# Banded attention: a new order of work on four engines of one core

### What is the reference?

```python
qkv = shift_token(x) @ wqkv                  # 128 -> 3 x 512: 8 heads of 64
q, k, v = split into heads
q = l2norm(q) * qs;  k = l2norm(k) * ksc     # t / norm(t)
q, k = rotary_xpos(q, k)                     # q*cos*scale + rotate_half(q)*sin*scale
mask = (i < j) | (i > j + 64)                # a query sees at most 64 keys back, own block of 64 and the one before
attn = softmax(where(mask, -big, 8 * q @ k.T))
x = x + (attn @ v).reshape(n, 512) @ wo
```

### Which lines change?

Only the order of calls in the four `sequence` functions changes; no function that computes is touched. On POOL, `scale(n+1,0)` moves ahead of `weigh(n,0)`, and `rotate(n+2,0)` behind `weigh(n,2)`. On PE, `project(n+2,0)` moves ahead of `turn_qk(n+1,0)`. On ACT, `keep_first` moves from the end of its own sequence into the next one, the two copies to `QKT` go ahead of `invert(n+1,1)`, and `invert(n+2,0)` ahead of `copy_values`. On DVE, `refine(n+1,0)` goes to the head of the sequence, `multiply(n+2,0)` ahead of `refine(n+1,1)`, and `sum_squares(n+2,0)` ahead of `residual(n-1)`.

```diff
@@ POOL, sequence(n, par)
+                    if not last_one(n):
+                        scale(n + 1, 0)
                     weigh(n, 0)
                     if not last_one(n):
-                        scale(n + 1, 0)
                         rotate(n + 1, 1, used(n))
                     weigh(n, 1)
                     if not last_one(n):
                         scale(n + 1, 1)
+                    weigh(n, 2)
+                    if not last_one(n):
                         rotate(n + 2, 0, use(n, 2) + 1)
-                    weigh(n, 2)
@@ PE, sequence(n, par)
                     turn_unit(n, 0, use(n, 1))
                     if not last_one(n):
-                        turn_qk(n + 1, 0, use(n, 2))
                         pe.wait_ge(sm["squared"], 2 * n + 4)
                         project(n + 2, par, 0)
+                        turn_qk(n + 1, 0, use(n, 2))
                     attend(n, par, 0, use(n, 1))
@@ ACT, sequence(n, par)
                     exponentials(n, 1)
+                    if not first(n):
+                        keep_first(n - 1, 1 - par)
                     if not last_one(n):
                         square(n + 1, 1)
                     copy(0, use(n, 1), ETa[:, :, :])
                     exponentials(n, 2)
                     if not last_one(n):
-                        invert(n + 1, 1)
                         copy(1, use(n, 2), half(0, 0))
                         copy(0, use(n, 2), half(1, 0))
+                        invert(n + 1, 1)
                         square(n + 2, 0)
                     copy(0, use(n, 3), ETa[:, :, :])
-                    keep_first(n, par)
                     if not last_one(n):
                         exponentials(n + 1, 0)
                         copy(0, use(n, 4), half(1, 1))
+                        invert(n + 2, 0)
                         copy_values(n + 1, 1 - par)
-                        invert(n + 2, 0)
                 sequences(act, sequence)
+                keep_first(LAST, LAST % 2)
@@ DVE, sequence(n, par)
+                    if not last_one(n):
+                        refine(n + 1, 0)
                     largest(n, 1)
                     invert(n, 0)
                     if not first(n):
                         copy(use(n, 0), ETb[:, :, :])
                     if not last_one(n):
-                        refine(n + 1, 0)
                         multiply(n + 1, 1)
...
                         sum_squares(n + 1, 1)
+                        multiply(n + 2, 0)
                         refine(n + 1, 1)
-                        multiply(n + 2, 0)
...
                     copy(use(n, 3), ETb[:, :, :])
+                    if not last_one(n):
+                        sum_squares(n + 2, 0)
                     if not first(n):
                         residual(n - 1)
                     if not last_one(n):
-                        sum_squares(n + 2, 0)
                         copy(use(n, 4), queries(1))
```

### What did one profiled run look like?

How to read it: one execution, slowest core, us unless ns; L and a number is a source line. 1 busy time by engine, 2 the same in 40 slices (tenths; PEclk the granted TensorE clock), 3 DMA queues, 4 the chain that set the end, 5 groups by cost and what they waited for, 6 DMA issues and landing times. The chain is left out here.

```text
span 6447.5 us, 112356 instructions
## 1 busy us (share of the span) xinstructions
PE 4952.8 (77%) x32011; PEld 3318.9 (51%) x32108; DVE 4378.2 (68%) x10756; ACT 3259.1 (51%) x6903; POOL 2307.3 (36%) x1555
## 2 busy tenths in 40 slices
PE   6777888777769879869969879866678657596777
PEld 5665555466646536536636536534433445343654
DVE  6997777699968648738858658648555267363774
ACT  6776888677756636637756536530112320203223
POOL 6996111099946426412236436400110000200110
PEclk8999999899989989989989999975589655798888
DMA  1000888500000000000000000000100000100000
GB/s 29 0 0 3 298 287 283 191 0 0 0 11 0 3 11 0 0 9 1 1 11 0 4 11 0 4 8 7 37 17 1 3 12 13 40 0 14 0 0 17
DMA packets 162590, 213.89 MB, mean 33 GB/s; under 512 B 54804, under 2 KB 90984, under 8 KB 162408
## 3 DMA queue, kind: packets, MB, share of 16 engines
q1 hardware_dynamic: 160360, 207.73, 10.1%
q0 software_dynamic: 2048, 4.20, 0.3%
HBM read 104.91 MB, written 106.95 MB: 33 GB/s over the span
## 5 line engine op out<-in xcount | busy, mean ns | idle before, releaser
L1841 POOL TENSOR_TENSOR l0b_S<-l0b_sim 128x1024 f32<-128x1024 f32 x256 | 494.1, 1967 | 135.4 <-ACT l0b_sim L1904 113.7
L1841 POOL TENSOR_TENSOR l0a_S<-l0a_sim 128x1024 f32<-128x1024 f32 x256 | 494.2, 1967 | 83.4 <-ACT l0a_sim L1904 62.6
L1876 PE MATMUL l0b_WT<-ident,l0b_w 128*128 128x128 f32 x2048 | 268.9, 287 | 64.0 <-DVE l0b_w L1974 59.4
L1876 PE MATMUL l0a_WT<-ident,l0a_w 128*128 128x128 f32 x2048 | 269.1, 287 | 63.5 <-DVE l0a_w L1974 58.6
L1974 DVE SCALAR_TENSOR_TENSOR l0b_w<-l0b_S,l0b_best,l0b_SG 128x1024 f32<-128x1024 f32 x256 | 311.2, 1276 | 8.3 <-ACT l0b_SG L1921 4.4
L1974 DVE SCALAR_TENSOR_TENSOR l0a_w<-l0a_S,l0a_best,l0a_SG 128x1024 f32<-128x1024 f32 x256 | 311.2, 1276 | 8.2 <-ACT l0a_SG L1921 4.5
L1876 PEld LDWEIGHTS l0b_WT<-ident,l0b_w 128*128 128x128 f32 x2048 | 240.4, 148 | 107.3 <-DVE l0b_w L1974 107.3
L1876 PEld LDWEIGHTS l0a_WT<-ident,l0a_w 128*128 128x128 f32 x2048 | 240.4, 148 | 106.9 <-DVE l0a_w L1974 106.9
L1921 ACT ACTIVATE l0b_SG<-l0b_S 128x1024 f32<-128x1024 f32 x256 | 260.5, 1026 | 55.1 <-DVE l0b_w L1974 50.3
L1921 ACT ACTIVATE l0a_SG<-l0a_S 128x1024 f32<-128x1024 f32 x256 | 260.5, 1026 | 54.1 <-DVE l0a_w L1974 48.9
L2288 ACT ACT_TABLE_LOAD x16 | 20.5, 1283 | 511.6 <-issue 305.5
(11 more groups left out here) (691 smaller groups left out, 14574.7 us busy)
## 6 DMA issues: line engine op xcount, KB each, us to landing
shifted_rows<-l0att_XS SPq DMA_DIRECT2D x256, 384.0 KB, 3.2
l0att_BD<-shifted_rows SPq DMA_DIRECT2D x256, 256.0 KB, 3.4
enter_raw<-L_attn_w SPq DMA_DIRECT2D x4, 512.0 KB, 6.9
token_rows<-l2ar_rows SPq DMA_DIRECT2D x32, 64.0 KB, 1.5
l2ae_wgt<-L_ffn_gate_w SPq DMA_DIRECT2D x32, 64.0 KB
l2ae_wut<-L_ffn_up_w SPq DMA_DIRECT2D x32, 64.0 KB
l2ae_wdt<-L_ffn_down_w SPq DMA_DIRECT2D x32, 64.0 KB
token_rows<-l2br_rows SPq DMA_DIRECT2D x32, 64.0 KB, 1.5
```

Source lines behind the costliest of these rows:

```text
L1841: pool.tensor_tensor(S[:, h, :].rearrange("p (a c) -> p a c", a=NK), a, c, ALU.add).then_inc(sm["summed"], 1)
L1876: o = pe.matmul(WT[:, n // 4, (n % 4) * P:(n % 4 + 1) * P], w[:, h % W_RING, n * P:(n + 1) * P], ident[:, :], start=h == 0 and n % 4 == 0, ...
```

### What were the times without the change?

| what | us |
|---|---|
| median of 3 runs | 6449.81 (6445.07 to 6453.1) |
| the profiled execution's own time | 6449.29 |
| its span, first to last instruction | 6447.5 |
| PE busy over the span | 4952.8 (77%) |
| DVE busy | 4378.2 (68%) |
| ACT busy | 3259.1 (51%) |
| POOL busy | 2307.3 (36%) |

### Did it help?

Run time went down by 1.5%.

The changed kernel took 6353.58 us (median of four runs, 6342.64 to 6360.72), the kernel before 6449.72 on the same chip (four runs, 6445.07 to 6453.1): a ratio of 0.9852, 95% interval 0.9835 to 0.9869. The profiled execution took 6358.41 us (span 6356.6). The forecast was 6359.

What follows compares the result with a forecast made beforehand. PE was taken to bound the kernel, with two holes a sequence. A sequence falls from 21.02 to about 19.5 us, 60 x 1.5 = 90 us saved, 6449.3 - 90 = 6359 us; range 6345 to 6412.

Steps and rivals of the forecast that it cites:

- The frame: PE comes first but is not full: 18.80 us own work in a 21.08 round, so at most 2.3 to win.
- Steps 2 and 3: Multiply(n+1,1) waits for PE alone, starting at 4.14, not 4.99; project(n+2,0), ahead of turn_qk(n+1,0), starts at 7.75.
- Hole one: PE idle between turn_unit(n,0) and turn_qk(n+1,0), held by DVE's ETb copy: 1.73 us, to shrink to 0.49.
- Step 4: ACT's QKT copies ahead of invert(n+1,1) end by 11.3, not 12.95; score(n+1,0) starts at 11.65, not 13.31.
- hole two: PE idle ahead of score(n+1,0) until ACT's QKT copies are done: 0.55 us, to shrink to 0.15.
- Step 5: PE's block from score(n+1,0) to the next head keeps its 7.77 us; POOL's scale ahead of weigh(n,0) costs nothing.
- Step 1: Refine(n+1,0) at DVE's head costs nothing, covered by the wait for score(n,1); without cover 0.4 to 0.8 a sequence.
- Rival B: Refine at DVE's head not covered, largest(n,1) slips by up to 0.8: saved 0.7 a sequence, 6407 us; chance 0.13.
- Step 6: DVE's `clipped` of n+2,0 gets in between POOL's weigh(n,2) and rotate(n+2,0); attend(n,1) has 0.7 to 1.0 to spare.
- Rivals C and D: DVE's `clipped` waits for POOL's weigh and rotate (6440 us), or until POOL pauses (6491 us); chance 0.07 each.
- The sum: 11.65 + 7.77 = 19.4, about 19.5 us a sequence with loose ends; 60 x 1.5 = 90 us saved.

Runs made afterwards that it cites:

- pool_old: The changed kernel with POOL's old order, weigh(n,0) ahead of scale(n+1,0) and rotate(n+2,0) ahead of weigh(n,2): 19.595 us a sequence, 6341.58 us.
- uncovered_reduce: The run uncovered with `clipped` made by a tensor_reduce over pairs instead of a tensor_scalar: 19.60 us a sequence, 6360.39 us.
- refine_only: The kernel before with one edit alone, refine(n+1,0) at the head of DVE's sequence: 20.23 us a sequence, 6389.22 us.
- act_old: The changed kernel with ACT's invert(n+1,1) again ahead of the two QKT copies: 20.63 us a sequence, 6402.34 us.
- uncovered: The changed kernel with sum_squares(n+2,0) again behind residual and ACT's invert(n+2,0) again behind copy_values: 20.02 us a sequence, 6375.35 us.

### Why the prediction came out right

- **The frame** held: one line of work on PE with two holes, and a gain that can be read as the time at which the products of queries and keys start.
- **Steps 2 and 3**: multiply at 4.13 (4.14 said), ending at 6.55 (6.56); project(n+2,0) at 7.83 (7.75); turn_qk without a wait at 9.65 (9.6). Hole one is 0.57 (0.49), so it gave 1.16. The swap alone gives nothing and the finished kernel loses 0.38 without it, so the move costs nothing, as said, but is no gain by itself either.
- **Step 4** had the mechanism and mis-sized its terms. The start in before was taken from a mask row with one of its two matmuls recorded, 0.23 late: hole two was 0.32, the block behind it takes 8.00, not 7.77, and the 0.36 from the copies to the score was 0.13. The copies end at 11.37 (11.3), and score(n+1,0) starts at about 11.64 (11.65), but not because of them: PE has no wait for `QKT` in the waits view of after, and hole two is gone, not 0.15. So that 11.65 was met is luck. The sum with the right block, 11.64 + 8.00 = 19.64, is what the round shows (19.63), against the 19.4 to 19.5 that was said. PE's own work is 18.97, not 18.80; the earlier trace rows came near it, with 247.4 / 13 = 19.03.
- **Step 5**: the block kept its pace, 7.46 from the products to the next head in both. Scale ahead of weigh costs nothing, and wins nothing either (pool_old).
- **Step 1** was right that the move costs nothing, and wrong about what it would cost without its cover. Rival B rested on 0.4 to 0.8, with everything down to the projection slipping; uncovered_reduce and refine_only have largest 0.27 late and lose nothing by it, because DVE waits 0.84 for PE's projection just behind. That wait is in the prediction's own numbers (the ETb copy done by 3.1, the projection at 4.09).
- **Step 6**: DVE got in between weigh and rotate, `clipped` 0.34 long in the round shown, and in all 60 such rounds of the four calls it ended 0.03 after the weigh, with rotate directly behind. Rivals C and D did not happen. C's mechanism is there once `clipped` comes after rotate has begun: 0.34 lost in act_old, 0.38 in uncovered, nothing in pool_old, where the slack (1.43, said as 0.7 to 1.0) covers it.
- **The sum**: 60 rounds by 1.44 are 86 us, the rest of the calls gives 2, other stages 2.3, where 60 by 1.5 = 90 was said. So the saving in a sequence was 0.06 less than said, and what lies outside the rounds made up for it. That the profiled execution met the forecast within 1 us is luck, with executions 18 us apart; the median is 5 below it.

### What carries over to other kernels?

Write one round of the fullest engine down as a line with holes, and give each edit the hole that it closes: edits that open the way for one another (here refine and the copies for the swap) are worth nothing or more, depending on what is done already, so their prices don't add. Before a block's start is taken from a row, compare the row's count with its siblings, and check the sum of the work against the windows view. A small instruction that can meet a long one of the engine that shares its port is best placed by when it arrives, or written in a form that doesn't meet it.

### What did the runs show that was not expected?

A `tensor_scalar` of 16 elements a partition took 0.17 alone, and 1.34 and 2.07 when it arrived 1.06 and 0.32 into a rotate of 2.36 on POOL: it ends when rotate ends. A reduction over 16 pairs, in the same place, took 0.19 and did not wait. The two-input instructions of refine were held by POOL's staging copies of 0.4 as well (0.30 and 0.42 for 0.17).
